# Decay rows of the first twelve tiles made by GpSimd during the projections, and the 40 leading maxima beside the last tile

**Trace summary.** How to read it: one execution, slowest core, us unless ns; L and a number is a source line. 1 busy time by engine, 2 the same in 40 slices (tenths; PEclk the granted TensorE clock), 3 DMA queues, 4 the chain that set the end, 5 groups by cost and what they waited for, 6 DMA issues and landing times.

```text
span 1061.0 us, 21075 instructions
## 1 busy us (share of the span) xinstructions
PE 972.1 (92%) x7705; PEld 582.1 (55%) x7705; DVE 886.4 (84%) x1720; ACT 669.2 (63%) x1139; POOL 579.5 (55%) x509
## 2 busy tenths in 40 slices
PE   2899999826899999999999999999999999898996
PEld 2687887611444554554544544554554555796663
DVE  7688888848598899899899889899899896585798
ACT  4577777620566666666666666666666667466884
POOL 6788894400465665565565565565565567202353
PEclk9899999955899999999999999999999999899998
DMA  4244554454202402402401402402401100100002
GB/s 162 75 149 130 163 178 142 140 148 124 53 18 59 107 17 61 107 16 61 107 16 61 107 16 61 107 16 61 107 16 60 57 1 1 24 1 1 1 1 79
DMA packets 89549, 74.60 MB, mean 70 GB/s; under 512 B 7218, under 2 KB 84808, under 8 KB 89448
## 3 DMA queue, kind: packets, MB, share of 16 engines
q1 hardware_dynamic: 87336, 69.07, 23.3%
q0 software_dynamic: 1536, 2.11, 0.8%
q10 hardware_dynamic: 576, 2.10, 0.5%
HBM read 46.64 MB, written 27.61 MB: 70 GB/s over the span
## 4 chain that ended last, share of the span: by engine, by line
PE 61%; DVE 16%; issue 10%; POOL 8%; ACT 3%; DMA 2%; SPq 0%; POOLq 0%; ACTq 0%; DVEq 0%
PE PS L1075 18%; PE PS L1057 10%; PE PS L1108 9%; PE PS L1113 9%; PE PS L1158 4%; DVE mxp L1426 3%; DVE acc L434 3%; PE PS L974 3%; PE PS L1087 3%; POOL KT L659 2%; PE PS L1186 2%; POOL E L601 1%; DVE PS L1423 1%; POOL E L594 1%; PE PS L1111 1%
## 5 line engine op out<-in xcount | busy, mean ns | idle before, releaser
L851 ACT ACTIVATE PB<-PS,bts 128x512 f32<-128x512 f32 (+3 forms) x640 | 382.6, 622 | 170.9 <-PE PS L1113 153.3
L434 POOL TENSOR_TENSOR acc<-acc,PB 128x512 f32<-128x512 f32 (+3 forms) x304 | 330.2, 1099 | 147.1 <-ACT PB L851 142.8
L1426 DVE TENSOR_REDUCE mxp<-PS 128x1 f32<-128x512 f32 x384 | 257.4, 685 | 76.7 <-PE PS L1057 76.4
L1075 PE MATMUL PS<-PB,V 128*64 128x512 f32 (+3 forms) x1280 | 287.6, 528 | 0.0
L1057 PE MATMUL PS<-A,BM 128*64 128x512 f16 (+3 forms) x1280 | 232.8, 363 | 22.6 <-DMA BM<-qT_d 11.1
L1108 PE MATMUL PS<-B,A 128*64 128x512 f16 (+3 forms) x1280 | 227.8, 348 | 4.5 <-DMA B<-mrow 4.2
L1113 PE MATMUL PS<-B,A 128*64 128x512 f16 (+3 forms) x1280 | 227.8, 348 | 0.0
L434 DVE TENSOR_TENSOR acc<-acc,PB 128x512 f32<-128x512 f32 (+1 forms) x208 | 174.5, 839 | 6.0 <-ACT PB L851 5.6
L1423 DVE CUSTOM_DVE_ANT_0 PS<-PS,mask_m 128x128 f32<-128x128 f32 (+3 forms) x256 | 123.6, 492 | 8.2 <-PE PS L1057 8.0
L1108 PEld LDWEIGHTS PS<-B,A 128*64 128x64 f16 x1280 | 76.9, 110 | 97.2 <-issue 57.9
L1057 PEld LDWEIGHTS PS<-A,BM 128*64 128x64 f16 x1280 | 74.0, 111 | 86.1 <-DVE mxp L1426 27.5
(11 more groups left out here) (205 smaller groups left out, 1433.6 us busy)
## 6 DMA issues: line engine op xcount, KB each, us to landing
v_d<-VS SPq DMA_DIRECT2D x16, 512.0 KB, 3.0
qT_d<-STQ SPq DMA_DIRECT2D x8, 1024.0 KB, 5.3
kT_d<-STK SPq DMA_DIRECT2D x8, 1024.0 KB, 7.3
B<-qT_d SPq DMA_DIRECT2D x32, 256.0 KB, 4.4
A<-kT_d SPq DMA_DIRECT2D x32, 256.0 KB, 2.7
V<-v_d SPq DMA_DIRECT2D x32, 256.0 KB, 3.5
A<-kT_d SPq DMA_DIRECT2D x8, 512.0 KB
BM<-qT_d SPq DMA_DIRECT2D x32, 128.0 KB, 5.3
```

What stands on the lines that cost most here:

```text
L434: eng.tensor_tensor(dst, dst, src, ALU.add).then_inc(added(iv, k, hd)[0], 1)
L851: a.activation(PB[:, unit % P_RING, c0:], s_bank(unit)[:, c0:], ACT.Exp, bias=bts[:, par, hd, s_:s_ + 1], scale=0.125).then_inc(exp_done, 1)
L1075: last = pe.matmul(o_bank(b)[rows, c0:], V[:, j, rows], PB[:, (2 * k + hd) % P_RING, c0:], start=j == 0, stop=j == block_tiles(b) - 1)
L1426: v.tensor_reduce(to, src, AX.X, ALU.max).then_inc(mx_read, 1)
```

**Old kernel.**

- median of 3 runs: 1060.42 us (1059.8 to 1061.44)
- profiled execution, its own time: 1062.74 us
- its span: 1061.0 us
- busy: PE (TensorE): 972.1 us, 92%
- busy: DVE (VectorE): 886.4 us, 84%
- busy: ACT (ScalarE): 669.2 us, 63%
- busy: POOL (GpSimd): 579.5 us, 55%

**Reference program.**

```python
q, k, v = (x @ W).reshape(B, T, H, D) ...      # q and k are then normalised (rms)
gate = softplus(einsum('bthd,hd->bht', k, u_n) / sqrt(D))
bias = -dist * (softplus(omega) * slopes) * gate    # dist = max(i - j, 0), one gate for each key j
scores = einsum('bihd,bjhd->bhij', q, k) / sqrt(D) + where(causal, bias, -inf)
y = einsum('bhij,bjhd->bihd', softmax(scores), v)
out = h + y @ Wproj                                  # then the feed-forward network
```

**Modification.**

- The decay rows are made in two parts. Those of tiles 0 to 11 (`NA` = 12) are made by GpSimd in its loop over the tiles, in tiles 11, 12 and 13, with ScalarE's exponential and logarithm at the end of tile 12. In the last tile TensorE transposes them behind the keys' projection and ScalarE copies them out. Those of tiles 12 to 15, and the table `BT` of key biases, follow on GpSimd after the last tile. VectorE makes none of them any more. The softplus is written as ln(1 + exp(-|x|)) + max(x, 0), as before, with -|x| formed by two subtractions.
- The loads of the first pair are split the same way: keys, queries, rows and values of tiles 0 to 11 are loaded ahead of the rest.
- The 40 leading maxima use six banks instead of two, those of the projections (`LEAD_RING` = 6). The transposes of the last tile and the copies that go with them stand between them in TensorE's and VectorE's order; the first negation comes after 24 maxima instead of 40.
- The tiles in SBUF are re-laid: `A2`, `B2`, `V` and `PB` share their place with the projection's weights alone, and the tiles of the maxima share theirs with nothing of the projections.

The diff, cut to its core (the feed-forward network's tiles, which take the place of `A2` to `PB` after the attention, and the index arithmetic of the loads are left out):

```diff
...
 MAX_END = [sum(m[0] <= b for m in MAXES) for b in range(NB)]
 LEAD = NMAX - 2 * (NSTEP // 2)
+NA = 12
+AHEAD = P * NA
+LEAD_RING = 6
...
+        wh = sb("wh", [P, 2, 3, H * D], F32R, pre)
+        wl = sb("wl", [P, 2, 3, H * D], F32R, pre)
         ids = sb("ids", [P, NT], I32, pre)
         far = sb("far", [P, NT], F32, pre)
         spec_ids = sb("spec_ids", [P, NT], I32, pre)
-        wh = sb("wh", [P, 2, 3, H * D], F32R, pre)
...
-        ot = ExitStack()
-        OT = sb("OT", [P, NP, T], F32, ot)
         att = ExitStack()
         A2 = sb("A2", [P, 2, T], F16, att)
         B2 = sb("B2", [P, 2, T], F16, att)
         V = sb("V", [P, NT, P], F32, att)
         PB = sb("PB", [P, P_RING, BLK], F32, att)
+        OT = sb("OT", [P, NP, T], F32, att)
         acc = sb("acc", [P, 2, 2, BLK], F32, att)
         lnr = sb("lnr", [P, BLK], F32, att)
         R = sb("R", [P, BLK], F32, att)
...
-        mxp = sb("mxp", [P, 2, NB, 2 * TPB, NB], F32, att)
-        nmf = sb("nmf", [P, 2, TPB, 2], F32, att)
-        nm = sb("nm", [P, D // (2 * TPB), 2, TPB], F16, att)
-        mrow = sb("mrow", [2 * 2 * TPB, P], F16, att)
-        ones = sb("ones", [P, D], F32, att)
...
-            tiles(store)
-            stage_q(NT // 2 - 1)
-            stage_k(NT // 2 - 1)
-            e.wait_ge(ct_copied, 2)
-            e.dma_start(c_d, CT[:, :]).then_inc(c_stored, 16)
...
@@ -516,13 +515,42 @@
                         at = 2 * TPB * i + TPB * hd
                         e.dma_start(B1[MAX_ROW:MAX_ROW + 1, hd, chunk(b)], mrow[at:at + TPB, :]).then_inc(mrow_in, 16)
-            load_a1(0, 0)
-            for c in range(NB):
+            for t in range(NT - 1):
+                store(t, t % 2, t // 2)
+            ahead, behind = slice(0, AHEAD), slice(AHEAD, T)
+            e.wait_ge(rows_set, 6)
+            e.wait_ge(rows_zeroed, 2)
+            e.wait_ge(k_stored, 16 * (NA // 2))
+            keys_of(0, 0, ahead, ld_a1_ahead)
+            e.wait_ge(q_stored, 16 * (NA // 2))
+            for c in range(NA // TPB):
                 high_queries(BM, 0, c, ld_bm[c])
-            for c in range(NB):
+            e.wait_ge(ct_copied, 2)
+            e.dma_start(c_d[:, ahead], CT[:, ahead]).then_inc(c_stored, 16)
+            e.wait_ge(c_stored, 16)
+            rows_of(0, 0, ahead, ld_a1_ahead)
+            store(NT - 1, (NT - 1) % 2, (NT - 1) // 2)
+            e.wait_ge(v_done, NT)
+            for r in range(2):
+                e.wait_ge(v_stored[r], 16 * (NA // 2))
+            for c in range(NA // TPB):
                 load_b(0, c)
                 load_kv(0, c)
+            stage_q(NT // 2 - 1)
+            stage_k(NT // 2 - 1)
+            e.wait_ge(ct_copied, 3)
+            e.dma_start(c_d[:, behind], CT[:, behind]).then_inc(c_stored, 16)
             load_rows((0, 1), 2)
+            e.wait_ge(c_stored, 32)
+            rows_of(0, 0, behind, ld_a1[0])
+            e.wait_ge(k_stored, 16 * (NT // 2))
+            keys_of(0, 0, behind, ld_a1[0])
+            e.wait_ge(q_stored, 16 * (NT // 2))
+            high_queries(BM, 0, NB - 1, ld_bm[NB - 1])
+            load_b(0, NB - 1)
+            for r in range(2):
+                e.wait_ge(v_stored[r], 16 * (NT // 2))
+            load_kv(0, NB - 1)
...
+            def tile_rows(part):
+                return (slice(0, NA), slice(0, NA), slice(0, NA + 1)) if part == 0 else (slice(NA, NT), slice(NA + 1, NT + 1), slice(NA + 1, NT + 1))
...
+            def gate_logits(part):
+                ts, own, rows_ = tile_rows(part)
+                e.wait_ge(gl_ready, ts.stop)
+                ch.inc(g.tensor_tensor(GL[:, own, :], GP[:, ts, 0, :], GP[:, ts, 1, :], ALU.add))
+                e.wait_ge(ld_u, 64)
+                ch.wait(e)
+                ch.inc(g.tensor_scalar(sp[:, rows_, :], GL[:, rows_, :], 0.0, None, ALU.max))
+                ch.wait(e)
+                ch.inc(g.tensor_tensor(na[:, rows_, :], GL[:, rows_, :], sp[:, rows_, :], ALU.subtract))
+                ch.wait(e)
+                g.tensor_tensor(na[:, rows_, :], na[:, rows_, :], sp[:, rows_, :], ALU.subtract).then_inc(sp_neg, 1)
+            def decays(part):
+                ts, own, rows_ = tile_rows(part)
+                e.wait_ge(sp_ln, part + 1)
+                ch.inc(g.tensor_tensor(sp[:, rows_, :], sp[:, rows_, :], na[:, rows_, :], ALU.add))
+                ch.wait(e)
+                if part == 0:
+                    ch.inc(g.tensor_tensor(cw[:, :], sp[:, NA, :], slope[:, :], ALU.mult))
+                    ch.wait(e)
+                ch.inc(g.tensor_tensor(c8[:, ts, :], sp[:, own, :], per_head(cw[:, :], ts.stop - ts.start), ALU.mult))
+                ch.wait(e)
+            def split_rows(part):
+                ts = tile_rows(part)[0]
+                n = ts.stop - ts.start
+                ch.inc(g.tensor_copy(CP[:, ts, :, 0], c8[:, ts, :]))
+                ch.inc(g.tensor_tensor(jc[:, ts, :], c8[:, ts, :], at_j[:, ts].rearrange("p (t o) -> p t o", o=1).broadcast_to([P, n, H]), ALU.mult))
+                ch.wait(e)
+                ch.inc(g.tensor_tensor(rest[:, ts, :], c8[:, ts, :], CP[:, ts, :, 0], ALU.subtract))
+                ch.inc(g.tensor_copy(CP[:, ts, :, 3], jc[:, ts, :]))
+                ch.wait(e)
+                ch.inc(g.tensor_copy(CP[:, ts, :, 1], rest[:, ts, :]))
+                ch.inc(g.tensor_tensor(jc[:, ts, :], jc[:, ts, :], CP[:, ts, :, 3], ALU.subtract))
+                ch.wait(e)
+                ch.inc(g.tensor_tensor(rest[:, ts, :], rest[:, ts, :], CP[:, ts, :, 1], ALU.subtract))
+                ch.inc(g.tensor_copy(CP[:, ts, :, 4], jc[:, ts, :]))
+                ch.wait(e)
+                g.tensor_copy(CP[:, ts, :, 2], rest[:, ts, :]).then_inc(cp_ready, 1)
...
                     set_rows(*rows[t])
+                if t == NA - 2:
+                    e.wait_ge(wp_split, 2)
+                    ch.inc(g.tensor_copy(off[:, :], off_i[:, :]))
+                    ch.wait(e)
+                    ch.inc(g.tensor_scalar(at_j[:, :], off[:, BIAS_AT[NB - 1]:], float(BLK * (NB - 1)), -1.0 / 64.0, ALU.add, ALU.mult))
+                    ch.wait(e)
+                    ch.inc(g.tensor_scalar(off[:, :], off[:, :], -0.125, None, ALU.mult))
+                if t == NA - 1:
+                    gate_logits(0)
+                if t == NA:
+                    decays(0)
+                if t == NA + 1:
+                    split_rows(0)
+            gate_logits(1)
+            decays(1)
+            split_rows(1)
+            for b in range(NB):
+                n, o = block_tiles(b), BIAS_AT[b]
+                g.tensor_tensor(BT[:, :, o:o + n], c8[:, 0:n, :].rearrange("p t h -> p h t"),
+                                off[:, o:o + n].rearrange("p (o n) -> p o n", o=1).broadcast_to([P, H, n]), ALU.mult).then_inc(bt_ready, 1)
             e.wait_ge(o_done, 2)
...
                 a.activation(SQ[:, H:, :].rearrange("p h d -> p (h d)"), KB.rearrange("p a n -> p (a n)"), ACT.Square).then_inc(sqk_ready, 1)
+                if last:
+                    rows_out(0, TB, slice(0, P * 8))
+                    rows_out(1, 5, slice(P * 8, AHEAD))
...
                 a.activation(VS[:, r, :], VB.rearrange("p a n -> p (a n)"), ACT.Copy).then_inc(v_copied, 1)
+                if t == NA:
+                    softplus(0)
+            def softplus(part):
+                rows_ = slice(0, NA + 1) if part == 0 else slice(NA + 1, NT + 1)
+                a.preload_act_table_set(EXP_LN_SET)
+                e.wait_ge(sp_neg, part + 1)
+                a.activation(na[:, rows_, :], na[:, rows_, :], ACT.Exp).then_inc(sp_exp, 1)
+                e.wait_ge(sp_exp, part + 1)
+                a.activation(na[:, rows_, :], na[:, rows_, :], ACT.Ln, bias=1.0).then_inc(sp_ln, 1)
+            def rows_out(i, tb, ts):
+                e.wait_ge(ct_done, i + 1)
+                a.activation(CT[:, ts], bank(tb)[0:NC * H, :].bitcast(F16)[:, 0:ts.stop - ts.start], ACT.Copy).then_inc(ct_copied, 1)
             tiles(step)
-            a.preload_act_table_set(EXP_LN_SET)
...
-                a.activation(CT[:, 1024 * k:1024 * (k + 1)], bank(tb)[0:NC * H, :].bitcast(F16), ACT.Copy).then_inc(ct_copied, 1)
+            softplus(1)
+            rows_out(2, TA, slice(AHEAD, T))
             def row(n, count):
...
+            row(2 * 2 * TPB, 2).then_inc(misc_read, 2)
             e.wait_ge(bt_ready, NB)
-            row(2 * 2 * TPB, 2).then_inc(misc_read, 2)
+            e.wait_ge(k_stored, 16 * (NT // 2))
...
+            def key_rows(ts, tb):
+                for i, t in enumerate(ts):
+                    last = pe.transpose(bank(tb).bitcast(F16)[0:NC * H, P * i:P * (i + 1)],
+                                        CP[:, t, :, :].rearrange("p h n -> p (h n)"), ident16[:, :])
+                last.then_inc(ct_done, 1)
...
                 project(KB, 1, r, (0, 1)).then_inc(k_done, 1)
+                if last_t:
+                    e.wait_ge(cp_ready, 1)
+                    e.wait_ge(stk_filled, t * 2 - 2)
```

(195 more changed lines are left out.)

10 lines of the change are left out of this document (removed).

**Effect.** Run time went down by 2.9%.

The changed kernel takes 1029.0 us (median of 4 runs, 1028.03 to 1031.14) where the kernel before takes 1060.26 (also of 4): a ratio of 0.9706 with a 95% interval of 0.9692 to 0.972, 31.2 us or 2.9% faster. The profiled execution took 1028.67 us with a span of 1026.9; as the one of before (1062.74 us) lay above its timed runs, the two traces differ by 34.1 us, and differences read from them come out a little larger than those of the times.

The account below looks back on a forecast made before the run. It took VectorE's reading of the 40 maxima as the limit: maxima from about 216 to 241 us, scores there instead of 269.5, about 28 us off 1060.4, a little kept for queued transfers, giving 1033 us (1025 to 1043).

Parts of the forecast that it names:

- their round trip through DRAM: Between projections and first scores: decay rows' transposes, copies, store and loads leave the path; with the other terms about 28 us.
- VectorE as the limit: During the 40 leading maxima: with six banks TensorE no longer alternates with VectorE, whose reading takes 22.4 us.
- 25 us from the first read to the scores: Leading maxima stage: 22.4 us of VectorE reads, 1.3 for key copies, about 1.5 for negations and gaps.
- the 1.5 us kept for negations and gaps: Within the leading maxima stage: about 1.5 us allowed on VectorE for negations and gaps, besides reads and key copies.
- the start move later: Start of the maxima: two more ScalarE copies (about 1.9 us) and early exponential and logarithm, together 4 us; start about 216.
- the small rows: Ahead of the first scores: small rows and the last quarter of the loads land within the maxima's time.
- The way to the other side: GpSimd after the change: some 40 small operations at 1.1 us, 44 us in the chain, ending at 1076; 0.03 slower.

**Why the prediction was right.**

The prediction was 1033 us (1025 to 1043), 28 us faster; measured were 1029.0 us and 31.2. Its points in order:

- It said that the decay rows (the extra key rows that carry the bias) and their round trip through DRAM leave the path, so that the 40 leading maxima (the products and reads that estimate the queries' maxima ahead of the first score) start when VectorE is free. Right, and the main cause of the outcome. Before, VectorE was done with the last tile's queries at 212.4 us and built the decay rows until 222.4; then the first maximum waited until 236.65 for transposes, copies, stores and loads in which the last tile's own keys and rows took part, although the leading maxima need only tiles 0 to 11. In the changed kernel those rows land at 214.98 and the first maximum runs at 215.08. With this one part undone (the loads of all tiles together after the last stores and the maxima behind them, all else as changed) the first maximum came at 234.19 and the kernel took 1046.94 us against 1061.71 of before: 16.6 us of the 31.2 by the ratios (0.9863 against 0.9706). Two things the prediction did not say. The round trip of the rows of tiles 0 to 11 is only just off the path: their store (4.55 us from 208.22) and load (2.20 us) still end the chain that leads to the first maximum, half a microsecond before VectorE's first read at 215.45. And VectorE's work on the decay rows, taken out by itself, counts for less than its 10 us: the kernel before with that work left out was 4.0 us faster (1058.11 against 1061.71), as the rows' store then came behind 1.2 MB of other stores and took 5.82 us instead of 3.17.
- It took VectorE as the limit once there are six banks. Right: VectorE's reads of the 40 maxima have 12.6 + 9.5 = 22.1 us of busy time, much as before (22.4), with 0.2 us of gaps between them where there had been 4.8. With two banks alone put back the kernel took 1035.95 us, 4.8 us more by the ratio (0.9751), and in the traces the first score came 8.0 us later. The limit has little behind it: with most of these reads cut from 512 to 128 columns the first score came only 1.6 us earlier, at 234.27, where SyncE's issues of the maxima's rows had ended at 233.15.
- Its 25 us from the first read to the scores was the term mis-sized, by 4.6 us: from the first read (215.45) to the first score (235.85) it was 20.4. The largest part is that the estimate added up the busy times of the reads. A read of 512 columns has 0.68 us, but one follows another every 0.54 to 0.60 us in the chain; without the key copies, the negation and the gaps, the 40 reads fill about 20.0 us and not 22.4. Another 1.7 us is that the first score needs only the bank of the 37th read and not all 40, and the 1.5 us kept for negations and gaps were 0.8. On the pace, the Trainium skill, page "VectorE: DVE Perf Modes", section "Why PSUM operands drop a tier", says that VectorE reads float32 from PSUM at its plain rate, and "Specifications" of that page gives 0.96 GHz; an estimate from that page is 512 / 0.96 = 533 ns for one read without its fixed part. The trace agrees: 0.54 to 0.60 us for one in the chain.
- It let the start move later by about 4 us, to 216. Nearly: 3.0 us, to 215.4. The norms of the last tile wait for a root that ScalarE reaches after two more copies (1.49 us together, from 205.52), and 1.3 us had been lost in the tiles ahead.
- It said that the small rows should land within this time. Right, and worth more than the prediction said, which had no term for it: before, 5.2 us lay between the last read and the first score, for negation, transpose, copy and transfers. With the negation and the transfers of its rows alone put back behind all 40 maxima the kernel took 1035.06 us, 4.6 us more by the ratio (0.9749).
- The way to the other side, GpSimd's 40 operations at 1.1 us each, did not come about: those of the second part took 0.29 to 0.37 us each, and they and the bias table ended at 226.2, beside the maxima. The 1.1 us belong to additions of 128x512, the second part's operations are of 128x64.

The four pieces, each measured alone by a ratio, are 16.6 (split loads), 4.8 (banks), 4.6 (early negation) and 4.0 us (decay work). That their sum, 30.0, comes so near to 31.2 is chance: each is uncertain by about 2 us; by the first scores in the traces they are 17.65, 7.96, 7.10 and 4.45, together 37.2 of 33.6, and they were undone in different kernels. The split loads and the decay work also hang together, as the maxima wait for the rows of tiles 0 to 11; what the decay work on VectorE would cost with the loads split was not measured. Left open is how much the lower clock of TensorE, 0.50 with two banks against 0.83 with six, adds to what two banks cost.

**What to carry to other kernels.**

Where engines stand still between two stages, ask which data the first work of the next stage needs, and split the stores and loads so that it doesn't wait for the last tile's: here undoing that split cost 16.6 us, while the removal of the work that VectorE did in the hole, with the loads still together, gave 4.0. The split needs the early rows, so the two are not rivals. Then look at what ends next: a stage with its own work back to back on one engine may have another queue close behind it, here about a microsecond, and a faster engine would win little more than that. And where instructions of one engine follow each other without gaps, take their spacing for an estimate and not the sum of their busy times: here that was 20.0 us against 22.4.

**What the runs showed of the hardware.**

An issue on SyncE's queue can itself take long behind many other transfers. The same store of the keys was issued in 0.37 us in the kernel before and in 5.64 us in the changed one, where twelve loads and the store of the queries had been issued just ahead of it; the issue of the rows' store behind it took 3.10 us instead of 0.33. With the loads put back behind the stores, all else as changed, the two took 0.37 and 0.33 us again. In SyncE's timeline of the changed kernel:

```profile
222.19 5.64 SPq L483 DMA_DIRECT2D kT_d<-STK  x1
227.87 3.10 SPq L542 DMA_DIRECT2D c_d<-CT  x1
231.01 2.63 SPq L516 DMA_DIRECT2D B<-mrow  x4
```

That is why four transfers of 1 KB each, ready at 229.95 us, were issued only from 231.01 on: SyncE issues in program order. And the same matmuls, in a stage that VectorE limits, were granted another clock when only the number of banks differed: 0.50 with two (all of the stretch at the lower level, 1.2 GHz) and a mean of 0.83 with six. With two banks the maxima's matmuls stood still 18 times in that stretch until VectorE had read, 6.6 us in all; with six it was 4 times, 1.7 us. TensorE's idle time as a whole was much the same, 6.2 us (28.30 - 22.09) and 6.4 (22.00 - 15.61), with six in fewer and longer pieces. Which of this the clock answers to, these runs do not show.
